# Layer 1's blocks on TensorE as three single-pass products, with the rests made by VectorE and GpSimd

### What is the reference?

```python
def _L0_rec_ref(x0, k0, k1, k2):          # x0: (1024, 40, 16)
    x = x0
    outputs = []
    for k in (k0, k1, k2):                # (128,40,40), (128,128,40), (128,128,40)
        x = jnp.einsum('bhd,bmd,ohm->bod', x, x0, k)
        outputs.append(jnp.sum(x, axis=-1))
    return jnp.concatenate(outputs, axis=1)
e = jnp.stack([tbl_0[ids[:, 0]], ..., tbl_39[ids[:, 39]]], axis=1)
z = _L0_rec_ref(e, L0_rec_k0, L0_rec_k1, L0_rec_k2)
h = jnp.concatenate([z, dense_ctx], axis=1)
h = jnp.maximum(h @ W_top1 + b_top1, 0.0)
h = jnp.maximum(h @ W_top2 + b_top2, 0.0)
y = h @ W_top3
```

### What does the change do?

From the second tile on (`EARLY`), blocks 1 to 6 of layer 1 are computed as layer 2's banks are: ScalarE rounds the product (`prodH`), VectorE (blocks 2, 4, 6) or GpSimd (1, 3, 5) makes the rest (`prodL`), and TensorE does three float32r matmuls on halves of the weights, which are split once at the start (`wS`). Each of the two engines has one buffer of halves. Block 0 and the first tile stay as they were, other than the steps at which the blocks are placed. `acc` has two buffers in place of four, `eBlk` one in place of two, and its transfers wait for `make_G`. The last piece of the dense network is reordered, and VectorE does half of its activations.

```diff
-ACCS = 4
+ACCS = 2
-BLOCK_AT = [2, 5, 8, 15, 18, 25, 28]
-X_HIGH, X_LOW, SUM_Z1 = 34, 36, 38
+WHO = {1: 1, 2: 0, 3: 1, 4: 0, 5: 1, 6: 0}
+TURNS = 3
+EARLY = GROUPS
+ROUND_AT = [None, 6, 7, 16, 17, 26, 27]
+REST_AT = [9, 19, 29]
+REST_BEHIND = 3
+BLOCK_AT = [2, 12, 14, 22, 24, 32, 34]
+X_HIGH, X_LOW, SUM_Z1 = 36, 37, 39
...
+        def splits(T, g, k):
+            T, g = group_at(T, g)
+            return TURNS * (T * GROUPS + g - EARLY) + k + 1
...
 (SyncE, load_blocks)
-                sp.wait_ge(eT_ready, S + 1)
+                if due(S):
+                    sp.wait_ge(g_ps, CHUNKS * S)
+                else:
+                    sp.wait_ge(eT_ready, 1)
...
-                    sp.dma_start(eBlk[n, g % 2, :, b, 0:M], eT[n, g % 2, :, :]
+                    sp.dma_start(eBlk[n, :, b, 0:M], eT[n, g % 2, :, :]
 (SyncE, group)
-                    load_shifts(T, g + 2, 0, 4)
-                if blocks:
-                    load_blocks(T, g + 1)
+                    load_shifts(T, g + 2, 0, 3)
+                if blocks and not first:
+                    load_blocks(T, g)
                 if load:
-                    load_shifts(T, g + 2, 4, BLOCKS)
+                    load_shifts(T, g + 2, 3, BLOCKS)
...
 (GpSimd)
+            def product_rest(T, g, k):
+                j = 2 * k + 1
+                pool.wait_ge(prod_high[1], splits(T, g, k))
+                pool.tensor_tensor(prodL[:, 1, :], prod[:, j, :], prodH[:, 1, :].bitcast(f32),
+                                   ALU.subtract).then_inc(prod_rest[1], 1)
...
+                        if i == REST_BEHIND and c < TURNS and nxt and not is_early(T, g + 1):
+                            product_rest(T, g + 1, c)
...
 (VectorE)
+            def product_rest(T, g, k):
+                j = 2 * k + 2
+                dve.wait_ge(prod_high[0], splits(T, g, k))
+                dve.tensor_tensor(prodL[:, 0, :], prod[:, j, :], prodH[:, 0, :].bitcast(f32),
+                                  ALU.subtract).then_inc(prod_rest[0], 1)
...
+            dve.wait_ge(wS_high, 1)
+            for k, j in enumerate(WHO):
+                d = dve.tensor_tensor(wS[:, k, 1, :], w0[:, j, :], wS[:, k, 0, :].bitcast(f32),
+                                      ALU.subtract)
+            d.then_inc(wS_ready, 1)
...
+            for k in (1, 3, 5):
+                dve.wait_ge(mlp_ps, BESIDE + k + 1)
...
+                dve.tensor_scalar(to, tail_bank(BESIDE + k), bias, 0.0, ALU.add,
+                                  ALU.max).then_inc(mlp_dve, 1)
...
 (ScalarE)
+            def round_product(T, g, j):
+                T, g = group_at(T, g)
+                S = T * GROUPS + g
+                who = WHO[j]
+                act.wait_ge(prod_ready, BLOCKS * S + j + 1)
+                if due(splits(T, g, (j - 1) // 2) - 1):
+                    act.wait_ge(prod_used, BLOCKS * S + j - 1 if j > 2 else BLOCKS * S + j - 2)
+                act.activation(prodH[:, who, :], prod[:, j, :], ACT.Copy).then_inc(prod_high[who], 1)
...
 (TensorE, add_block)
-                pe.matmul(pX1[:, :], w0[:, j, :], prod[:, j, :], start=j == 0,
-                          stop=j == BLOCKS - 1).then_inc(prod_used, 1)
+                if j in WHO and not is_early(T, g):
+                    who = WHO[j]
+                    high, low = wS[:, j - 1, 0, :], wS[:, j - 1, 1, :]
...
+                    pe.wait_ge(prod_rest[who], splits(T, g, (j - 1) // 2))
+                    pe.matmul(pX1[:, :], high, prodH[:, who, :], start=False, stop=False)
+                    pe.matmul(pX1[:, :], low, prodH[:, who, :], start=False, stop=False)
+                    pe.matmul(pX1[:, :], high, prodL[:, who, :], start=False,
+                              stop=j == BLOCKS - 1).then_inc(prod_used, 1)
+                else:
+                    pe.matmul(pX1[:, :], w0[:, j, :], prod[:, j, :], start=j == 0,
+                              stop=j == BLOCKS - 1).then_inc(prod_used, 1)
...
+            def dense_end():
+                b = slice(*PIECES[-1])
+                w = PIECES[-1][1] - PIECES[-1][0]
+                pe.wait_ge(z2_ready, TILES)
+                for k in range(4):
+                    pe.matmul(tail_bank(BESIDE + k), w1[:, 1, k * 128:(k + 1) * 128], z2[:, b],
+                              start=False, stop=False)
+                pe.wait_ge(z3_ready, TILES)
+                for k in range(4):
+                    pe.matmul(tail_bank(BESIDE + k), w1[:, 2, k * 128:(k + 1) * 128], z3[:, b],
+                              start=False, stop=True).then_inc(mlp_ps, 1)
+                for i in range(4):
...
+                    for k in range(2):
+                        a = pe.matmul(tail_bank(BESIDE + 4 + k), w2[:, i, k * 128:(k + 1) * 128],
+                                      h1[:, i, 0:w], start=i == 0, stop=i == 3)
...
```

More of the change, by code:

```diff
@@ L58 @@
 PRODUCT_AT = [None, 1, 1, 11, 11, 21, 21]
-BLOCK_AT = [2, 5, 8, 15, 18, 25, 28]
-X_HIGH, X_LOW, SUM_Z1 = 34, 36, 38
+WHO = {1: 1, 2: 0, 3: 1, 4: 0, 5: 1, 6: 0}
[6 more added lines that the diff above has]
+X_HIGH, X_LOW, SUM_Z1 = 36, 37, 39
 PRODUCT_LATE = [13, 16, 19, 22, 25, 28, 31]
 BLOCK_LATE = [16, 19, 22, 25, 28, 31, 34]
-X_HIGH_LATE, X_LOW_LATE, SUM_Z1_LATE = 36, 37, 38
+X_HIGH_LATE, X_LOW_LATE, SUM_Z1_LATE, AHEAD_LATE = 36, 37, 38, 39
 FETCH_FIRST, FETCHES = 7, (12, 14, 11, 11)
@@ L77 @@
 DENSE_FIRST = 4
-LATE = 2
+LATE, IDLE = 2, 6
 DENSE_AT = ([5 * n for n in range(DENSE_FIRST)]
@@ L94, in sem @@
             return ctx.enter_context(nc.semaphore(name))
[L96 to L99, removed]
         ident = sb("ident", [128, 128])
-        mask = sb("mask", [128, CHUNK_B])
         w0 = sb("w0", [PR, BLOCKS, H], align=LINE)
@@ L105, in build @@
         k2 = sb("k2", [H, M, H], align=LINE)
-        b1 = sb("b1", [128, 4])
-        b2 = sb("b2", [128, 2])
         w1 = sb("w1", [128, 3, 512])
         w2 = sb("w2", [128, 4, 256])
-        w3 = sb("w3", [128, 2])
         mixed = sb("mixed", [128, B])
@@ L120, in build @@
         dense, w1d = wide[:, 0:B], wide[:, B:B + 512]
-        eT = sb("eT", [128, 2, CHUNKS, M])
+        wS = sb("wS", [PR, len(WHO), 2, H], f32r, align=LINE)
+        prodH = sb("prodH", [PR, 2, NG], f32r, align=LINE)
+        prodL = sb("prodL", [PR, 2, NG], f32r, align=LINE)
         eRep = sb("eRep", [PR, 2, NG], align=LINE)
@@ L129, in build @@
         x2 = sb("x2", [128, 2, H], align=LINE)
-        eBlk = sb("eBlk", [128, 2, CHUNKS, CHUNK_B, GM], align=LINE)
         G = sb("G", [H, 2, GM, TILE_B], align=LINE)
@@ L136, in build @@
         h2 = sb("h2", [128, 2, PIECE])
+        eBlk = sb("eBlk", [128, CHUNKS, CHUNK_B, GM], align=LINE)
+        eT = sb("eT", [128, 2, CHUNKS, M])
+        idx_all = sb("idx_all", [128, ALL_GROUPS * FIELDS], i32)
+        off = sb("off", [128, FIELDS], i32)
+        idx = sb("idx", [128, 2, FIELDS], i32)
+        rows = sb("rows", [128, 2, FIELDS, D])
+        mask = sb("mask", [128, CHUNK_B])
+        b1 = sb("b1", [128, 4])
+        b2 = sb("b2", [128, 2])
+        w3 = sb("w3", [128, 2])
         Gflat = G[:, :, :, :].rearrange("p a m b -> p (a m b)")
@@ L174, in build @@
         prod_used = sem("prod_used")
+        wS_high = sem("wS_high")
+        wS_ready = sem("wS_ready")
+        prod_high = [sem("prod_high0"), sem("prod_high1")]
+        prod_rest = [sem("prod_rest0"), sem("prod_rest1")]
         xH_ready = sem("xH_ready")
@@ L190, in build @@
         mlp_act = sem("mlp_act")
+        mlp_dve = sem("mlp_dve")
         stored = sem("stored")
@@ L219, in all_tiles @@
             tile(0)
-            with nc.Fori(1, TILES - 1, engines=bass.OrderedEngineSet([eng.engine]), hint_back_edge=True) as t:
+            with nc.Fori(1, TILES - 1, engines=bass.OrderedEngineSet([eng.engine]),
+                         hint_back_edge=True) as t:
                 tile(t)
@@ L228, in is_late, with is_early @@
             return is_tile(T, 0) and g == 0
+        def is_early(T, g):
+            return isinstance(T, int) and T * GROUPS + g < EARLY
+        def splits(T, g, k):
+            T, g = group_at(T, g)
+            return TURNS * (T * GROUPS + g - EARLY) + k + 1
         def fills(T, g):
@@ L293, in load_blocks @@
                 S = T * GROUPS + g
-                sp.wait_ge(eT_ready, S + 1)
+                if due(S):
+                    sp.wait_ge(g_ps, CHUNKS * S)
+                else:
+                    sp.wait_ge(eT_ready, 1)
                 for b in range(CHUNK_B):
                     n = slice(b * D, (b + 1) * D)
-                    sp.dma_start(eBlk[n, g % 2, :, b, 0:M], eT[n, g % 2, :, :]
+                    sp.dma_start(eBlk[n, :, b, 0:M], eT[n, g % 2, :, :]
                                  ).then_inc(eBlk_in[g % 2], 16)
             def group(T, g, load, blocks):
+                first = is_tile(T, 0) and g == 1
+                if first:
+                    load_blocks(T, g)
                 if load:
@@ L321, in tile @@
                 for g in range(GROUPS):
```

(103 more changed lines are left out.)

### Where does the old version spend its time?

How to read it: one execution, slowest core, us unless ns; L and a number is a source line. 1 busy time by engine, 2 the same in 40 slices (tenths; PEclk the granted TensorE clock), 3 DMA queues, 4 the chain that set the end, 5 groups by cost and what they waited for, 6 DMA issues and landing times.

```text
span 1320.7 us, 26001 instructions
## 1 busy us (share of the span) xinstructions
PE 1282.3 (97%) x5536; PEld 972.5 (74%) x5536; DVE 1029.8 (78%) x2983; ACT 814.2 (62%) x2806; POOL 994.3 (75%) x867
## 2 busy tenths in 40 slices
PE   1899999999999999999999999999999999999998
PEld 1567777777777777777777777777777777777787
DVE  3688988778888878888887788878788887676563
ACT  2566666666666666666666666666666666655563
POOL 7889888777888878787887778788787877653451
PEclk9999999999999999999999999999999999999999
DMA  6363222222221222122122222212222221210000
GB/s 189 86 193 102 53 59 68 71 67 53 69 65 40 65 71 71 48 68 60 44 68 70 67 51 70 63 41 65 71 71 48 69 59 44 67 48 24 3 1 1
DMA packets 136339, 84.02 MB, mean 64 GB/s; under 512 B 94175, under 2 KB 104671, under 8 KB 135968
## 3 DMA queue, kind: packets, MB, share of 16 engines
q1 hardware_dynamic: 125984, 80.28, 21.1%
q0 software_dynamic: 10240, 2.64, 2.8%
HBM read 76.31 MB, written 3.94 MB: 61 GB/s over the span
## 4 chain that ended last, share of the span: by engine, by line
PE 93%; DVE 3%; issue 1%; DMA 1%; POOL 1%; ACT 0%; SPq 0%; DVEq 0%; POOLq 0%
PE Y L750 22%; PE Y L752 21%; PE Y L751 21%; PE pX L659 14%; PE pG L671 5%; PE pP L683 5%; DVE acc L465 2%; PE pP L728 1%; PE pG L683 1%; POOL rows L347 1%; DVE prod L429 1%; PE pP L723 0%; PE pP L721 0%; PE pP L724 0%; PE pG L647 0%
## 5 line engine op out<-in xcount | busy, mean ns | idle before, releaser
L590 ACT ACTIVATE scaled<-Y,eT 128x128 f32<-128x128 f32 x2560 | 732.2, 371 | 454.3 <-PE Y L752 445.1
L465 DVE SCALAR_TENSOR_TENSOR acc<-Y,eT,acc 128x128 f32<-128x128 f32 x2560 | 702.2, 342 | 238.9 <-PE Y L752 230.6
L750 PE MATMUL Y<-k1H,xH 128*128 128x512 f32 x1280 | 634.8, 496 | 3.8 <-DVE xL L435 1.5
L379 POOL TENSOR_TENSOR acc<-acc,scaled 128x512 f32<-128x512 f32 x384 | 497.4, 1295 | 136.0 <-ACT scaled L590 125.3
L752 PE MATMUL Y<-k1H,xL 128*128 128x512 f32 x1280 | 502.9, 393 | 0.0
L751 PE MATMUL Y<-k1L,xH 128*128 128x512 f32 x1280 | 501.4, 392 | 0.0
L347 POOL DMA_INDIRECT rows<-in_table,idx x300 | 301.5, 1005 | 50.1 <-issue 23.2
L750 PEld LDWEIGHTS Y<-k1H,xH 128*128 128x128 f32 x1280 | 241.4, 189 | 93.9 <-issue 49.1
L751 PEld LDWEIGHTS Y<-k1L,xH 128*128 128x128 f32 x1280 | 242.3, 189 | 86.4 <-issue 51.2
L752 PEld LDWEIGHTS Y<-k1H,xL 128*128 128x128 f32 x1280 | 240.1, 188 | 56.0
L375 POOL TENSOR_TENSOR acc<-scaled 128x512 f32<-128x512 f32 x128 | 165.5, 1293 | 106.0 <-ACT scaled L590 105.3
(11 more groups left out here) (64 smaller groups left out, 274.2 us busy)
## 6 DMA issues: line engine op xcount, KB each, us to landing
prod<-e SPq DMA_DIRECT2D x224, 240.0 KB
eRep<-e SPq DMA_DIRECT2D x32, 240.0 KB
rows<-in_table,idx POOLq DMA_INDIRECT x300
eBlk<-eT SPq DMA_DIRECT2D x256, 10.0 KB
e<-rows SPq DMA_DIRECT2D x192, 20.0 KB
G<-in_k SPq DMA_DIRECT2D x1, 2560.0 KB, 11.1
mixed<-e SPq DMA_DIRECT2D x64, 40.0 KB
k<-in_k SPq DMA_DIRECT2D x1, 2560.0 KB, 9.7
```

Of the source, the lines that this page charges most:

```text
L379: pool.tensor_tensor(total, total, scaled[:, i, :], ALU.add).then_inc(add_done, 1)
L465: dve.scalar_tensor_tensor(total, Y[s % RING][:, q * H:(q + 1) * H], eT[:, g % 2, c, m:m + 1], total, ALU.mult, ALU.add).then_inc(stt_done, 1)
L590: o = act.activation(scaled[:, a, q * H:(q + 1) * H], Y[s % RING][:, q * H:(q + 1) * H], ACT.Copy, scale=eT[:, g % 2, c, m:m + 1])
L750: pe.matmul(y_, xH[:, half, x], k1H[:, w], start=True, stop=False)
```

### How long did it take before?

| | before |
|---|---|
| time, median of 3 runs | 1324.51 us (1324.34 to 1324.84) |
| profiled execution, own time / span | 1322.58 / 1320.7 us |
| TensorE matmul, busy | 1282.3 us (97%) |
| TensorE weight load, busy | 972.5 us (74%) |
| VectorE busy | 1029.8 us (78%) |
| ScalarE busy | 814.2 us (62%) |
| GpSimd busy | 994.3 us (75%) |
| TensorE in the chain of work that ended last | 93% |
| granted TensorE clock, mean | 1.0 of full speed |
| float32r matmuls of layer 2 (three lines) | 1280 each |
| `add_block`: matmul instructions, blocks | 448, 224 |
| VectorE multiply of one 120x512 product, mean | 764 ns |
| ScalarE copy of 128x512 to float32r (`xH`), mean | 618 ns |

### What did the forecast say?

The prediction took TensorE to bound the kernel: 1324.5 us less 29.5 for the blocks, less 1.5 for the end, plus 3 for waits on GpSimd, gives 1296.5 us, with a range of 1291 to 1305.

### Did it help?

The kernel now needs 7.4% more time.

The changed kernel takes 1421.67 us (median of 4 runs, 1421.11 to 1423.13) against 1324.42 us before: ratio 1.0741, 95% interval 1.0724 to 1.0758. It is 97 us slower.

A forecast was written before the change was run, and what follows sets the result against it.

The forecast's parts named there:

- TensorE bounds the kernel: Whole run: TensorE matmuls busy 97% of the span, 93% of the chain; a block's saving shortens the run unless another engine becomes late.
- A block saves 0.17 to 0.18 us: Layer 1 blocks on TensorE: three float32r matmuls take 0.69 us against 0.86; 168 blocks give 29 to 30 us.
- The added work lies on engines with room: VectorE gets 84 rests of some 0.7 us, 59 us in all, to about 84% busy, placed where it waited for banks.
- ScalarE's 168 roundings of 0.6 us cost nothing: ScalarE rounds 168 products at about 0.6 us each, counted as work on an engine with room.
- GpSimd is the tight engine: Blocks 1, 3, 5: a rest takes 1.29 us against 1.34 us idle in a chunk; late rests and sums cost 3 us.
- The single diagonal buffer and two sum buffers cost nothing: The diagonal buffer is refilled about ten steps before use and should cost nothing; two sum buffers neither.
- The end is worth 1.5 us: Last dense layer: layer 2's share moves ahead of the wait for the last copy and activations are shared, saving 1.5 us.
- The way to the other side: GpSimd late in every chunk with a rest, TensorE waiting 67 us, ending at about 1361 us; slower by over 0.2%: 0.03.
- The sum of 1296.5 us: Whole kernel's forecast time: 1324.5 - 29.5 - 1.5 + 3 = 1296.5 us.
- the 3 us of waits: Allowance for GpSimd's late rests at blocks 1, 3 and 5 and its late sums for VectorE's folds: 3 us in all.

The follow-up runs named there:

- the move in the real kernel: The changed kernel with nothing left out, blocks 1, 3 and 5 going to TensorE at steps 14, 24, 34 in place of 12, 22, 32: 1367.63 us, ratio 1.0330.

### Why was the prediction wrong?

The main cause of the outcome is that an operation of VectorE's that reads two operands from SBUF and a tensor operation of GpSimd hold each other up when they meet. In the changed kernel such operations of VectorE's took 681 ns in the mean where they met none of GpSimd's, and up to 4906 ns where they did. The change put 84 such subtractions on VectorE (the rests, a product less its rounded half) and 84 more operations on GpSimd, into stretches where GpSimd already worked half the time on additions. VectorE's rests took 1.893 us in place of 0.7, and its 224 multiplications rose from 764 to 1247 ns. Together these two groups grew from 164 to 431 us of VectorE's time (272.2 + 159.0), where 59 us more had been counted. VectorE became 96% busy in the middle of the run, and TensorE waited. With both kinds of operation stood in for by a reduction with one SBUF operand, at the same number of instructions and waits, 1421.7 us fell to 1336.2 us. What is left of the loss has a second cause: TensorE reaches blocks 1, 3 and 5 before GpSimd's rests are ready. With these blocks moved two steps later as well the time came to 1296.6 us. By the order in which the two are taken away, the second operand makes 71 to 85 us of these 125 us, and the place of the blocks 40 to 54.

Point by point:

- TensorE bounds the kernel, so what a block loses on TensorE comes off the end as long as no other engine becomes late: the first half held before the change, and the condition is what failed after it. TensorE's share of the chain fell from 93% to 47%.
- A block saves 0.17 to 0.18 us, 29.5 us in all: right in kind, a little large. A block took 0.70 us in place of 0.86, which is 0.16 us, or 27 us for 168. With all rests left out the kernel took 1302.4 us, 22 us less than before, the new end included.
- The added work lies on engines with room; VectorE gets 84 rests of some 0.7 us, to about 84% busy: this is the step that failed. The durations of one operation, 0.7 us and 764 ns, were taken as fixed and added. They held only where no tensor operation of GpSimd's ran beside them. The trace of before showed it: where two multiplications met the last 0.4 us of an addition of GpSimd's the pair took 1.56 us, while pairs that met none took 1.28 us; and the subtraction `xL`, of the same length but with one operand in PSUM, took 0.68 us even where it lay wholly under an addition (from 1200.61 us, under an addition from 1200.15 to 1201.45). The pair and its addition in that trace:

```profile
419.50 1.56 DVE L429 TENSOR_TENSOR prod<-prod,eRep 120x512 f32<-120x512 f32 x2
418.61 1.29 POOL L379 TENSOR_TENSOR acc<-acc,scaled 128x512 f32<-128x512 f32 x1
```

- ScalarE's 168 roundings of 0.6 us cost nothing: held. They took 647 ns each in the changed kernel, and the kernel of 1296.6 us makes all of them, at 648 ns each.
- GpSimd is the tight engine, and its rests can come late for blocks 1, 3 and 5, for 3 us in all: the mechanism was right, and this term of the sum was far too small. Freed of collisions it cost 40 us, since the banks behind the block at step 12 feed, by way of ScalarE, the very additions that GpSimd does before its next rest. A loop of 10.34 us a chunk in the median had closed, where slack had been counted. Placing those three blocks two steps later brought it to 9.80 us, and the kernel from 1336.2 us to 1296.6 us.
- The single diagonal buffer and two sum buffers cost nothing: held as far as measured. With the blocks all in plain float32 and both buffers as changed, the kernel took 1324.4 us, ratio 1.0005 (0.9995 to 1.0015). In the changed kernel GpSimd did wait 27.8 us for VectorE's sums; with the plain blocks and the same two buffers that wait was gone, so it came from VectorE's lateness.
- The end is worth 1.5 us: the end did shorten by that, from 19.7 to 18.1 us behind VectorE's last sum. In the kernel with plain blocks 1.6 us were given back ahead of it; where was not looked into.
- The way to the other side, GpSimd late at each of 84 blocks and each late fold, 0.4 us each, 67 us: the sign was that of the outcome, and both waits came. TensorE's matmuls waited 49.0 us for GpSimd's rests and 38.4 us for VectorE's folds, where 34 us each had been priced. But this price came from lateness alone, with each operation at its usual length. In the changed kernel the collisions and the lateness came together.

The sum of 1296.5 us is within 0.1 us of the kernel without collisions and without the loop (1296.55 us). That does not make it right for this kernel: it is what was left when the collisions, which were not in the sum, and the loop, which was in it for 3 us, had been taken out. The agreement is closer than its terms deserve, and part of it is luck: the blocks gave about 27 us in place of 29.5, and the 3 us of waits were not needed once the blocks stood later, so two misses cancel.

The Trainium skill, "SBUF — State Buffer", section "Who interferes with whom", states that a VectorE instruction with two SBUF inputs contends with a GpSimd instruction that reads SBUF, that one with at most one SBUF input outside the two-port modes does not, and that the port pair they share is an exclusive lock. These runs agree that the first kind contends and the second does not: 1893 ns in the mean against about 680 ns for the same 120x512 elements. The same section says that the order of issue decides who blocks. Here both sides were held up in turn: GpSimd's rest took 1.73 us at 707.05, behind a rest of VectorE's that had started at 706.47. But VectorE's rest at 418.40 took 4.58 us, although it is recorded as started 0.27 us before the first of the three operations that it sat through (418.67). So the order of the recorded starts does not tell who is held up.

What stays open: by what rule the one or the other engine is held up; how the 54 us of the move in the real kernel divide between the loop itself and the collisions that it lined up, and whether some place for the rests avoids GpSimd's additions. The latter was not tried.

### What carries over to other kernels?

Before work is moved to VectorE or GpSimd, look where its operands lie: an operation of VectorE's with two SBUF operands can cost its own time plus all that it meets of GpSimd's tensor operations (4.58 us in place of 0.68 beside three of them here), and the more GpSimd is busy, the longer every such operation gets, the old ones too. Add the engines' times not only by share but around each new wait. If an engine's new product is needed by TensorE ahead of the step that feeds the same engine, the two form a loop whose round may be longer than the stage, and moving the consumer behind that step can be worth more than making the work shorter.

### What did the runs show of the hardware?

- A waiting operation of VectorE's did not get in between GpSimd's operations when these ran back to back: it sat through three in a row (418.67 to 422.42 us) and took 4.58 us in place of 0.68. So did 19 of the 84 rests, with 4.57 to 4.91 us each.
- The indirect gathers that GpSimd issues also grow beside VectorE's operations with two SBUF operands: 1064 ns in the mean after the change and 964 ns with one operand only. Single ones took 1.23 us where a multiplication ran, as at 701.41 us (VectorE's two ran from 700.36 to 702.42), and about 0.96 us elsewhere.
- Collisions cost nothing where there is slack: with plain blocks the multiplications took 898 ns in place of 764, and the time did not change.
